# Row sends of token groups 5, 6 and 7 moved behind the early tiles' adds and gathers on GpSimd's queue

## The chip, the core and the metric

One core of a Trainium2 chip runs the kernel. The metric is the device time of one execution in microseconds; for the kernel before it is the median of three runs. TensorE (PE), VectorE (DVE), ScalarE (ACT), GpSimd (POOL) and SyncE (SP) each run their own instruction stream, and they meet in semaphores. SP and POOL also issue the DMAs: SP the plain ones, POOL the indirect ones, whose row addresses come from an index column.

## The reference, cut to what matters

```python
h = _layernorm(x) * (1 + ca) + sa
x = x + ga * _L0_attn_ref(h, ...)            # a gated scan over the sequence, then W_out
h = _layernorm(x) * (1 + cb) + sb            # 4096 tokens of 256 numbers
gate_scores = softmax(h @ Wg + bg)           # 8 experts
topk_scores, topk_idx = top_k(gate_scores, 2)
for e in range(8):                           # only the two chosen have a weight
    y = gelu(h @ W1[e] + b1[e]) @ W2[e] + b2[e]
    output = output + y * combine_w[..., e:e + 1]
x = x + gb * output
```

## The kernel before

The 4096 tokens are eight groups of 512 (g = 0 to 7). The first part, up to about 280 us, computes the first half of the layer for one group after another. For each group it then chooses every token's two experts and the two rows of a table in HBM, `disp_x`, to which the token goes. The table has one region of rows per expert. POOL carries the tokens there: `send(g, half)` issues four indirect DMAs, two for each of two blocks of 128 tokens, and each moves 128 rows of 264 numbers (L658). The sends of a group count on a semaphore of their own: `sent0` for groups 0 to 3, `sent4`, `sent5`, and `sent6` for groups 6 and 7 together.

The second part works through the experts in tiles of 256 table rows. A tile's rows are loaded by SP into the single buffer `xin`, with two plain DMAs (L469 and L465). PE turns them (L1136, the function `turn`), in the middle of the tile before. ACT and DVE split them into a high and a low half, `fh` and `fl`. PE multiplies with W1 (L1145) and, some steps behind, with W2 into `yb` (L1172). ACT makes the gelu (L958, L959), DVE its low half `hl` (L1622). At a tile's end DVE takes a column block out of `xin` (`columns`, L1387), after which SP may load the next rows, and makes the tile's result `ysb` in two halves (L1651). POOL then adds each half to the output with an indirect adding DMA (L700), and between the two it issues two gathers (L695) of the rows `gbr` that scale the next result.

Eight tiles run ahead of the loops over the experts, in straight code: the early tiles, i = 0 to 4 with expert 0 and i = 5 to 7 with expert 1. They start before all tokens have been sent, so their rows are bounded by how many tokens of expert 0 or 1 earlier groups have sent. SP therefore waits in two places before it loads rows. Ahead of tile 3's rows it waits for all eight sends of group 5 and then loads a bound into a register:

```python
if i == 3:
    e.wait_ge(S["second_bound"], 1)
    e.wait_ge(S["sent5"], SENT)       # SENT = 16 * 8
    bound(1)
...
early_load()
```

Ahead of the first rows of the loops, which are the ninth rows in all (here tile 8's), it waits for all sixteen sends of groups 6 and 7 (`e.wait_ge(S["sent6"], 2 * SENT)`) and loads two packed counts.

All of this order is written by hand; each engine executes its stream in the order in which it stands there. POOL's adds wait too: `add_first` for the tile's first result and for both adds of the tile before to have landed, `add_second` for the first add of its own tile to have landed. The adds' DMAs read and write the same output rows, so none may pass another.

Of the kernel before, what the change touches and what calls it, by code (L numbers as in the profile page):

```python
# [55 lines left out]
def build(nc, x, rms, split, W_K, W_ugg, W_out, Wg, bg, W1, b1, W2, b2, c, wmod, out):  # L56
    x_rows = x.rearrange("b s d -> (b s) d")
    out_rows = out.rearrange("b s d -> (b s) d")
    Xd = nc.dram_tensor("disp_x", (SPARE + 128, DW), F32, kind="Internal").ap()
# [6 lines left out]
    with ExitStack() as ctx:  # L66
        def sb(stack, name, shape, dt=F32):
            return stack.enter_context(nc.sbuf_tensor(name, shape, dt))

        h2all = sb(ctx, "h2all", [128, 4 * NG, DW])  # L70
# [32 lines left out]
        pos = sb(ctx, "pos", [128, 2, 4 * NG], I32)  # L103
# [103 lines left out]
        S = {name: ctx.enter_context(nc.semaphore("s_" + name)) for name in SEMAPHORES}  # L207
# [340 lines left out]
        def pool_program(e):  # L548
# [93 lines left out]
            def ln2_modulate_half(half):  # L642
                g = NG - 1
                b = g // 2
                e.wait_ge(S["x2_scaled_last"], half + 1)
                hv = h2all[:, 4 * g + 2 * half:4 * g + 2 * half + 2, 0:D]
                link(e, e.tensor_tensor(hv, hv, bc(mod(b, 4), 2), ALU.mult), "pool_own")
                e.tensor_tensor(hv, hv, bc(mod(b, 3), 2), ALU.add).then_inc(S["h2_ready_last"], 1)

            def send(g, half):  # L650
                name = "sent0" if g < 4 else "sent4" if g == 4 else "sent5" if g == 5 else "sent6"
                e.wait_ge(S["places_ready"], g + 1)
                e.wait_ge(S["weights_ready"], g + 1)
                e.wait_ge(S["pads_sent0"], 32)
                e.wait_ge(S["pads_zeroed"], 16 * (E + 2))
                for j in range(4 * g + 2 * half, 4 * g + 2 * half + 2):
                    for p in (pos[:, 0, :], pos[:, 1, :]):
                        e.indirect_dma_start(out=Xd, out_offset=bass.IndirectOffsetOnAxis(ap=p[:, j:j + 1], axis=0),  # L658
                                             in_=h2all[:, j, :], in_offset=None).then_inc(S[name], 16)

            for g in range(NG):
                if g == 0:
                    gate_wout(0)
                    ln1_modulate(1)
                beside(g, 0)
                gate_h(g)
                if g == 1:
                    token_columns()
                if g >= 3:
                    send(g - 3, 1)  # L670
                beside(g, 1)
                if g == NG - 1:
                    split_low(e, 0, 4)
                    split_low(e, 0, 5)
                if g + 2 < NG:
                    ln1_modulate(g + 2)
                if g >= 1:
                    ln2_modulate(g - 1)
                if g % 2 == 1 and g + 1 < NG:
                    gate_wout(g // 2 + 1)  # L680
                if g == 2:
                    e.wait_ge(S["pad_places"], 1)
                    e.wait_ge(S["pads_zeroed"], 16 * (E + 2))
                    pads_put(e, 0)
                if g >= 2:
                    send(g - 2, 0)
            g = NG - 1
            send(g - 2, 1)

            due, grow, to_registers, _, _ = counter(e, "pool", ("y_ready", "meta_copied", "y_sent0", "y_sent1", "gb_loaded"))  # L690

            def gather():
                due("meta_copied", 1)
                for j in range(2):
                    e.indirect_dma_start(out=gbr[:, j, :], out_offset=None, in_=modd.rearrange("b (n d) -> (b n) d", d=D),  # L695
                                         in_offset=bass.IndirectOffsetOnAxis(ap=xm[:, j, 5:6].bitcast(I32), axis=0))\
                        .then_inc(S["gb_loaded"], 16)

            def add(j):
                e.indirect_dma_start(out=out_rows, out_offset=bass.IndirectOffsetOnAxis(ap=tokb[:, j:j + 1], axis=0),  # L700
                                     in_=ysb[:, j, :], in_offset=None, compute_op=ALU.add)\
                    .then_inc(S["y_sent1" if j else "y_sent0"], 16)

            def add_first():
                due("y_ready", 1)
                due("y_sent0")
                due("y_sent1")
                add(0)

            def add_second():  # L710
                due("y_sent0", 16)
                add(1)
                grow("y_sent1", 16)
# [3 lines left out]
            for i in range(NE):  # L717
                if i == 0:
                    e.wait_ge(S["x2_stored0"], 16 * (NG // 2))
                    e.wait_ge(S["x2_stored1"], 16 * (NG // 2))  # L720
                if i in (2, 3):
                    send(g - 1, i - 2)
                if i in (4, 5):
                    send(g, i - 4)
                add_first()
                if i == 0:
                    ln2_modulate_half(0)
                    ln2_modulate_half(1)
                due("y_ready", 1)
                gather()  # L730
                add_second()

            e.wait_ge(S["pad_places"], 2)
            e.wait_ge(S["few_ready"], 1)
# [1031 lines left out]
        @block.gpsimd  # L1766
        def _(e):
            pool_program(e)
# [33 lines left out]
```

## Time and profile before

| what | value |
|---|---|
| median of 3 runs | 719.49 us (714.74 to 720.92) |
| the profiled execution's own time | 719.75 us |
| its span, first to last instruction | 717.6 us |
| PE busy | 676.3 us, 94% |
| DVE, ACT, POOL busy | 505.8, 415.9 and 397.4 us |
| mean granted TensorE clock | 0.985 |

The profile shows one execution, 719.75 us by its own time, of which 717.6 us lie between the first and the last instruction. Its times are microseconds from the first instruction. A busy share is an average over the whole program; what the change touches lies between 276 and 395 us.

### The profile page before, as it was taken

Reading aid. Unit: us, or ns where it says so; the run is one execution under the profiler, and the core shown is the slowest. Engines: PE = TensorE matmul, PEld = TensorE weight load, DVE = VectorE, ACT = ScalarE, POOL = GpSimd, SP = SyncE. Lnnn points to the kernel's source line nnn. Section 1 sums busy time; section 2 is a strip of 40 time slices with the busy share of each in tenths; the row PEclk is TensorE's granted clock in tenths of the full one; section 3 lists DMA queues with packets and bytes.
Section 4 is the critical chain, followed back from the end, with each engine's and each line's share of the span. In section 5 each row is a group of like instructions: output and inputs, shape, how many; then the busy total and the mean of one; then the engine's idle time right before and its main releaser. Section 6 shows DMA issues by size and latency. Waiting matters only on the chain.

```text
span 717.6 us, 16030 instructions
## 1 busy us (share of the span) xinstructions
PE 676.3 (94%) x4794; PEld 618.8 (86%) x4794; DVE 505.8 (70%) x1750; ACT 415.9 (58%) x1067; POOL 397.4 (55%) x316
## 2 busy tenths in 40 slices
PE   5699999999999999889989999999999999999993
PEld 2578888788888888889979999999999999999993
DVE  4969789999889887575855556558875575475552
ACT  4555665557564655475555656656666566475651
POOL 2065535787768467175764537347666355373533
PEclk9899999999999999899999999999999999999997
DMA  8370111302112422246534454566654654634433
GB/s 299 99 268 8 53 60 45 120 30 90 53 38 82 141 77 84 68 96 156 115 90 74 76 126 70 129 139 176 147 117 75 159 99 109 152 68 72 67 54 44
DMA packets 50219, 72.24 MB, mean 101 GB/s; under 512 B 5904, under 2 KB 42076, under 8 KB 50144
## 3 DMA queue, kind: packets, MB, share of 16 engines
q0 software_dynamic: 16384, 27.02, 20.7%
q1 hardware_dynamic: 33760, 44.32, 19.8%
q8 instruction: 34, 0.56, 0.3%
q14 instruction: 41, 0.34, 0.2%
HBM read 48.32 MB, written 23.01 MB: 99 GB/s over the span
## 4 chain that ended last, share of the span: by engine, by line
PE 69%; DVE 10%; DMA 9%; issue 6%; ACT 3%; POOL 2%; another core or an unknown queue 1%; SPq 0%; POOLq 0%; DVEq 0%; ACTq 0%
PE yb L1172 19%; PE mm L1036 19%; PE mm L1145 14%; PE yb L1061 6%; DMA out_x<-ysb,tokb 5%; PE yb L1145 2%; PE tp L1145 2%; PE tp L1136 2%; DMA gbr<-mod_rows,xm 2%; DMA h2all<-in_L_wmod 1%; PE mm L1152 1%; PE tp L1051 1%; DVE ytmp L1643 1%; DVE ysb L1651 1%; DVE hl L1622 1%
## 5 line engine op out<-in xcount | busy, mean ns | idle before, releaser
L700 POOL DMA_INDIRECT out_x<-ysb,tokb x68 | 110.5, 1625 | 170.6 <-DVE ysb L1651 121.7
L958 ACT ACTIVATE hh<-mm,vT 128x256 fp32r<-128x256 f32 (+1 forms) x222 | 105.7, 476 | 139.5 <-PE mm L1145 110.8
L1172 PE MATMUL yb<-SH,hh 128*128 128x256 f32 x528 | 152.9, 290 | 5.2 <-DVE hl L1622 3.0
L1172 PE MATMUL yb<-SH,hl 128*128 128x256 f32 x528 | 147.6, 280 | 0.7 <-issue 0.4
L1172 PE MATMUL yb<-SL,hh 128*128 128x256 f32 x528 | 147.5, 279 | 0.5 <-issue 0.5
L1622 DVE TENSOR_TENSOR hl<-mm,hh 128x256 fp32r<-128x256 f32 (+1 forms) x222 | 89.2, 406 | 73.9 <-ACT mm L959 62.2
L1145 PE MATMUL mm<-fh,SH 128*128 128x256 f32 x396 | 112.4, 284 | 3.8 <-DVE fl L1383 2.0
L1145 PE MATMUL mm<-fl,SH 128*128 128x256 f32 x396 | 110.9, 280 | 1.2 <-issue 1.2
L1145 PE MATMUL mm<-fh,SL 128*128 128x256 f32 x396 | 110.8, 280 | 0.1
L1036 PE MATMUL mm<-xh,WH 128*128 128x512 f32 x256 | 107.3, 419 | 2.0 <-DVE xl L1378 1.8
L1172 PEld LDWEIGHTS yb<-SH,hh 128*128 128x128 f32 x528 | 100.0, 189 | 7.5 <-DVE hl L1622 5.1
L1172 PEld LDWEIGHTS yb<-SL,hh 128*128 128x128 f32 x528 | 100.3, 190 | 0.8 <-issue 0.8
L1036 PE MATMUL mm<-xl,WH 128*128 128x512 f32 x256 | 100.9, 394 | 0.0
L1036 PE MATMUL mm<-xh,WL 128*128 128x512 f32 x256 | 100.9, 394 | 0.0
L1172 PEld LDWEIGHTS yb<-SH,hl 128*128 128x128 f32 x528 | 99.9, 189 | 1.0 <-issue 0.9
L959 ACT ACTIVATE mm<-mm,vT 128x256 f32<-128x256 f32 (+1 forms) x222 | 99.8, 449 | 0.0
L695 POOL DMA_INDIRECT gbr<-mod_rows,xm x72 | 72.9, 1013 | 22.0 <-issue 21.6
L1145 PEld LDWEIGHTS mm<-fh,SH 128*128 128x128 f32 x396 | 75.2, 190 | 5.9 <-issue 3.3
L1145 PEld LDWEIGHTS mm<-fh,SL 128*128 128x128 f32 x396 | 75.2, 190 | 1.4 <-issue 1.4
L1145 PEld LDWEIGHTS mm<-fl,SH 128*128 128x128 f32 x396 | 75.4, 190 | 0.6 <-issue 0.6
L658 POOL DMA_INDIRECT disp_x<-h2all,pos x64 | 62.5, 977 | 20.5 <-issue 17.1
L1036 PEld LDWEIGHTS mm<-xh,WH 128*128 128x128 f32 x256 | 48.8, 191 | 13.9 <-issue 2.4
(273 smaller groups left out, 1478.1 us busy)
## 6 DMA issues: line engine op xcount, KB each, us to landing
xin<-disp_x SPq DMA_DIRECT2D x72, 132.0 KB
wraw<-in_L_ffn_W SPq DMA_DIRECT2D x8, 1024.0 KB
h2all<-in_L_ffn_W SPq DMA_DIRECT2D x8, 1024.0 KB
xb<-in_L_attn_x SPq DMA_DIRECT2D x8, 512.0 KB, 7.1
out_x<-x2b SPq DMA_DIRECT2D x8, 512.0 KB
mb<-mod_rows SPq DMA_DIRECT2D x3, 768.0 KB, 6.2
wraw<-in_L_attn_W_ugg SPq DMA_DIRECT2D x1, 1536.0 KB, 12.0
gbr<-mod_rows,xm POOLq DMA_INDIRECT x72
```

What stands on the lines that cost most here:

```text
L658: e.indirect_dma_start(out=Xd, out_offset=bass.IndirectOffsetOnAxis(ap=p[:, j:j + 1], axis=0), in_=h2all[:, j, :], in_offset=None).then_in ...
L695: e.indirect_dma_start(out=gbr[:, j, :], out_offset=None, in_=modd.rearrange("b (n d) -> (b n) d", d=D), in_offset=bass.IndirectOffsetOnAx ...
L700: e.indirect_dma_start(out=out_rows, out_offset=bass.IndirectOffsetOnAxis(ap=tokb[:, j:j + 1], axis=0), in_=ysb[:, j, :], in_offset=None, ...
L958: e.activation(hh[:, f, c_], u, ACT.Gelu_apprx_tanh, bias=bias)
L959: e.activation(u, u, ACT.Gelu_apprx_tanh, bias=bias)\
L1036: i = e.matmul(mm[q][:, :], a[:, k, c0:c0 + 128], b[g % 2][:, k, :], start=(k == 0 and t == 0), stop=(k == 1 and t == 2))
L1051: i = e.transpose(tp[k][:, j * 128:(j + 1) * 128], xnb[:, j, k * 128:(k + 1) * 128], ident[:, :])
L1061: i = e.matmul(yb[j // 2][:, (j % 2) * D:(j % 2 + 1) * D], og[:, n % 2, j * 128:(j + 1) * 128], wog[(g // 2) % 2][:, hc, :], start=(hc == ...
L1136: i = e.transpose(rowsT[:, k, j * 128:(j + 1) * 128], xin[:, j, k * 128:(k + 1) * 128], ident[:, :])
L1145: i = e.matmul(bank(f, banks)[:, 0:TE], a[:, k, f * 128:(f + 1) * 128], b[:, k, :], start=(k == 0 and t == 0), stop=(k == 1 and t == 2))
L1172: i = e.matmul(yb[0][:, j * D:(j + 1) * D], a[:, f, j * 128:(j + 1) * 128], b[:, f, :], start=(f == 0 and j == 0 and t == 0), stop=(f == N ...
L1622: e.tensor_tensor(hl[:, f, w_], bank(f, banks)[:, w_], hh[:, f, w_].bitcast(F32), ALU.subtract)\
```

## The change

Four of group 5's eight sends stood on POOL's queue ahead of the first gather. They now stand one by one in the early tiles 0 and 1: one between the gathers and the second add of each of these tiles, and one behind that second add. The sends of groups 6 and 7 stood in fours ahead of the first add of tiles 2, 3, 4 and 5. They now stand in the same tiles behind the gathers: one ahead of the second add and three behind it. Nothing else differs; SP, PE, ACT and DVE keep their streams.

```diff
-            def send(g, half):
+            def send(g, half, part=slice(0, 4)):
...
-                for j in range(4 * g + 2 * half, 4 * g + 2 * half + 2):
-                    for p in (pos[:, 0, :], pos[:, 1, :]):
-                        e.indirect_dma_start(out=Xd, out_offset=bass.IndirectOffsetOnAxis(ap=p[:, j:j + 1], axis=0),
-                                             in_=h2all[:, j, :], in_offset=None).then_inc(S[name], 16)
+                j0 = 4 * g + 2 * half
+                for j, q in ((j0, 0), (j0, 1), (j0 + 1, 0), (j0 + 1, 1))[part]:
+                    e.indirect_dma_start(out=Xd, out_offset=bass.IndirectOffsetOnAxis(ap=pos[:, q, j:j + 1], axis=0),
+                                         in_=h2all[:, j, :], in_offset=None).then_inc(S[name], 16)
...
             g = NG - 1
-            send(g - 2, 1)
...
-                if i in (2, 3):
-                    send(g - 1, i - 2)
-                if i in (4, 5):
-                    send(g, i - 4)
                 add_first()
                 if i == 0:
                     ln2_modulate_half(0)
                     ln2_modulate_half(1)
                 due("y_ready", 1)
                 gather()
+                if i < 2:
+                    send(g - 2, 1, slice(2 * i, 2 * i + 1))
+                elif i < 6:
+                    send(g - 1 + (i - 2) // 2, i % 2, slice(0, 1))
                 add_second()
+                if i < 2:
+                    send(g - 2, 1, slice(2 * i + 1, 2 * i + 2))
+                elif i < 6:
+                    send(g - 1 + (i - 2) // 2, i % 2, slice(1, 4))
```

In the rows that follow, a line number is that of each kernel, so the gathers and adds move up by one line. `disp_x<-h2all,pos` is a send, `gbr<-mod_rows,xm` a gather, `out_x<-ysb,tokb` an add, and `x8` is a count of like instructions in a row.

POOL, from the end of the first part to tile 0's first add, in the kernel before:

```order
L637 TENSOR_TENSOR h2all<-h2all,mb 128x4x256
L640 TENSOR_TENSOR h2all<-h2all,mb 128x4x256
L658 DMA disp_x<-h2all,pos 34944x264 x8
L695 DMA gbr<-mod_rows,xm 128x256 x2
L700 DMA out_x<-ysb,tokb 4096x256
```

The same place in the changed kernel:

```order
L637 TENSOR_TENSOR h2all<-h2all,mb 128x4x256
L640 TENSOR_TENSOR h2all<-h2all,mb 128x4x256
L658 DMA disp_x<-h2all,pos 34944x264 x4
L694 DMA gbr<-mod_rows,xm 128x256 x2
L699 DMA out_x<-ysb,tokb 4096x256
```

Four of the eight sends have left this place, and the first two gathers stand four instructions earlier.

POOL, from tile 0's gathers to tile 2's first add, before (tile 0's second add and tile 1's first stand together as x2):

```order
L695 DMA gbr<-mod_rows,xm 128x256 x2
L700 DMA out_x<-ysb,tokb 4096x256 x2
L695 DMA gbr<-mod_rows,xm 128x256 x2
L700 DMA out_x<-ysb,tokb 4096x256
L658 DMA disp_x<-h2all,pos 34944x264 x4
L700 DMA out_x<-ysb,tokb 4096x256
```

The same place now:

```order
L694 DMA gbr<-mod_rows,xm 128x256 x2
L658 DMA disp_x<-h2all,pos 34944x264
L699 DMA out_x<-ysb,tokb 4096x256
L658 DMA disp_x<-h2all,pos 34944x264
L699 DMA out_x<-ysb,tokb 4096x256
L694 DMA gbr<-mod_rows,xm 128x256 x2
L658 DMA disp_x<-h2all,pos 34944x264
L699 DMA out_x<-ysb,tokb 4096x256
L658 DMA disp_x<-h2all,pos 34944x264
L699 DMA out_x<-ysb,tokb 4096x256
```

Group 5's last four sends stand around the second adds of tiles 0 and 1, the last of them behind tile 1's second add; group 6's first four have left the place ahead of tile 2's first add.

SP, the load of tile 3's rows with the waits of each instruction, the same in both kernels:

```order
L488 REGISTER_ALU
L473 TENSOR_LOAD boundi [waits s_second_bound,s_sent5,s_meta_copied,s_rows_turned]
L474 REGISTER_ALU
L475 REGISTER_ALU
L476 REGISTER_ALU
L458 ISA
L469 DMA xin<-disp_x 128x264
L458 ISA
L469 DMA xin<-disp_x 128x264
L391 DMA wraw<-in_L_ffn_W 128x8x256 [waits s_split_low2,s_split_low1]
```

Nothing moved on SP: the wait for `sent5` stands ahead of the two row loads and of the load of a weight matrix (W2 of expert 2).

## Rows read from the trace of the kernel before

**Rows 1.** The page: the chain that ended last, by engine.
```profile
PE 69%; DVE 10%; DMA 9%; issue 6%; ACT 3%; POOL 2%; another core or an unknown queue 1%; SPq 0%; POOLq 0%; DVEq 0%; ACTq 0%
```

**Rows 2.** Timeline of PE: start, duration; the turns of tile 3's and tile 8's rows.
```profile
327.78 0.60 PE L1136 MATMUL tp<-ident,xin 128*128 128x128 f32 x4
...
392.47 0.60 PE L1136 MATMUL tp<-ident,xin 128*128 128x128 f32 x4
```

**Rows 3.** Timeline of SP's queue: row loads for tiles 2, 3 and 8.
```profile
300.58 1.40 SPq L469 DMA_DIRECT2D xin<-disp_x  x2
...
317.22 0.97 SPq L469 DMA_DIRECT2D xin<-disp_x  x2
...
383.56 0.95 SPq L465 DMA_DIRECT2D xin<-disp_x  x2
```

**Rows 4.** Timeline of DVE: the columns and the first result at tile 1's end.
```profile
316.16 0.16 DVE L1387 TENSOR_REDUCE xm<-xin 128x16 f32<-128x16 f32 x1
...
317.14 0.48 DVE L1651 SCALAR_TENSOR_TENSOR ysb<-ytmp,wB,gbr 128x256 f32<-128x256 f32 x1
```

**Rows 5.** Timeline of POOL from tile 0's second add; in brackets idle before, releaser.
```profile
313.11 1.63 POOL L700 DMA_INDIRECT out_x<-ysb,tokb  x1 [0.30 <-issue]
317.91 1.75 POOL L700 DMA_INDIRECT out_x<-ysb,tokb  x1 [3.17 <-DVE ysb L1651]
319.97 1.44 POOL L695 DMA_INDIRECT gbr<-mod_rows,xm  x1 [0.30 <-issue]
321.72 0.98 POOL L695 DMA_INDIRECT gbr<-mod_rows,xm  x1 [0.30 <-issue]
325.97 1.62 POOL L700 DMA_INDIRECT out_x<-ysb,tokb  x1 [3.27 <-DMA out_x<-ysb,tokb]
327.90 1.02 POOL L658 DMA_INDIRECT disp_x<-h2all,pos  x1 [0.30 <-issue]
```

**Rows 6.** Timeline of POOL in the loops: a tile's two adds, with two gathers between them.
```profile
473.35 1.55 POOL L700 DMA_INDIRECT out_x<-ysb,tokb  x1 [3.40 <-DVE ysb L1651]
...
478.92 1.62 POOL L700 DMA_INDIRECT out_x<-ysb,tokb  x1 [1.42 <-DMA out_x<-ysb,tokb]
```

**Rows 7.** Timeline of POOL: a send that waited for scattered rows to land.
```profile
124.70 0.96 POOL L658 DMA_INDIRECT disp_x<-h2all,pos  x1 [2.80 <-DMA disp_x<-prem,prei]
```

**Rows 8.** DMA share in tenths, 300 to 306 us, 40 slices.
```profile
DMA  0000000000495632048894000000000000009989
```

**Rows 9.** Timeline of POOL: tile 5's two adds, with two gathers between them.
```profile
374.42 1.80 POOL L700 DMA_INDIRECT out_x<-ysb,tokb  x1 [4.09 <-DVE ysb L1651]
...
379.10 1.63 POOL L700 DMA_INDIRECT out_x<-ysb,tokb  x1 [0.30 <-issue]
```

**Rows 10.** Windows: stretch, length, busy PE PEld DVE ACT POOL, PEclk, DMA share.
```profile
287.00:290.60 3.60, 1.20 (x6) 0.74 (x5) 0.49 (x2) 0.22 (x1) 1.76 (x2) 0.89 0.81 227
290.60:296.60 6.00, 5.94 (x29) 5.94 (x29) 3.28 (x20) 4.95 (x16) 0.00 (x0) 0.50 0.21 20
...
298.10:312.75 14.65, 12.81 (x112) 12.40 (x111) 10.53 (x45) 10.18 (x25) 8.62 (x7) 1.00 0.18 33
...
366.57:381.11 14.54, 12.91 (x103) 11.90 (x102) 6.92 (x24) 7.94 (x21) 8.27 (x7) 1.00 0.36 87
```

**Rows 11.** Timeline of ACT in tile 0: two gelus and what they waited for.
```profile
286.40 0.47 ACT L958 ACTIVATE hh<-mm,vT 128x256 fp32r<-128x256 f32 x1 [4.44 <-remote]
...
290.69 0.48 ACT L958 ACTIVATE hh<-mm,vT 128x256 fp32r<-128x256 f32 x1 [3.47 <-remote]
```

**Rows 12.** Timeline of POOL: the last sends before tile 0's first gather.
```profile
281.76 0.96 POOL L658 DMA_INDIRECT disp_x<-h2all,pos  x1 [0.31 <-issue]
...
285.56 0.96 POOL L658 DMA_INDIRECT disp_x<-h2all,pos  x1 [0.30 <-issue]
286.83 0.98 POOL L695 DMA_INDIRECT gbr<-mod_rows,xm  x1 [0.30 <-issue]
```

**Rows 13.** DMA share in tenths, 282 to 292 us, 40 slices.
```profile
DMA  9400094000860007899999989999852553997794
```

## The prediction, made before the changed kernel had run

> **What bounds the kernel now.** I read the chain that ended last first: 69% of it is TensorE [rows 1]. Then I read PE's timeline through the early tiles, to see at which instructions PE can be made to wait for rows: the turns, where it needs the rows of the next tile in `xin`. In the kernel before it never waits there. Tile 3's rows are asked for at 317.22 us [rows 3], right behind VectorE's column reduction at 316.16 us [rows 4], and they are turned at 327.78 us [rows 2]. What such a load takes is seen at tile 2's rows: the issue begins at 300.58 us [rows 3], and the slices of the DMA share show two humps, the last of them over at 303.3 us [rows 8]. That is 2.7 us to the last byte; with an estimated 0.3 us for the semaphores, 3.0 us. So tile 3's rows lie ready for about 7.5 us before PE wants them. This reserve is what the change spends.
>
> **The sends of group 5.** SP may not ask for tile 3's rows before all eight sends of group 5 have landed, and the changed kernel issues the last of them behind tile 1's second add. I follow POOL's queue with the times of before. A send takes 1.27 us of the queue: from 281.76 to 285.56 us three of them pass [rows 12].
> - Tile 0's second add started at 313.11 us [rows 5]. One send now stands ahead of it: it starts at 314.4 and ends at 316.0 us.
> - Tile 1's first add must wait until that add has landed. Before, this took at most 3.2 us (314.74 to 317.91, and the releaser was VectorE's result, 317.14 plus 0.48 us) [rows 4, 5]. In the loops, with two gathers behind it, an add took 4.0 us to land (474.90 to 478.92) [rows 6]. With one send behind it I take 3.5 us: tile 1's first add runs from 319.5 to 321.3 us.
> - Two gathers follow, 3.0 us as before (319.66 to 322.70) [rows 5], and a send: 325.6 us. The second add waits for the first to land, 4.0 us behind 321.3, which is over by then; it ends at 327.5 us. The last send is issued by 328.8 us.
> - A scatter of rows into the same table let its waiter go 2.8 us after its issue [rows 7]. That row's transfer is far smaller than a send's 135 KB, and no row of before shows a wait for a send, so I take 2.8 us: all of group 5 has landed at 331.6 us.
> - SP then loads the bound into a register and issues: 0.9 us, as from the end of the columns at 316.32 to 317.22 us [rows 3, 4]. With the 3.0 us of the load the rows are there at 335.5 us.
>
> PE gets to the turn at 327.78 us as before, and now waits 7.7 us for it. The turn stands in the middle of PE's stream, so everything behind waits too; no later row load of the early tiles is free of this delay, since each starts from the columns of the tile before. The bounds: if tile 1's first add is not held (317.91 us) and a send lands in no time, the wait is 3.3 us; if the first add lands as late as it did before beside a 1 MB weight load (319.66 to 325.97, 6.3 us) [rows 5] and tile 0's second add takes 4.0 us, it is 9.9 us. That weight load itself now stands behind the same wait on SP's queue. It brings a weight of expert 2, for the loops, and I cost its delay at nothing; the work of the early tiles 3 to 7 covers it.
>
> By the Trainium skill (DMA: Bandwidth & Descriptors, "Anatomy of one DMA") a DMA that GpSimd issues takes about 2.0 us plus its bytes at 436 GB/s, for a send 2.3 us; the wait would then be 7.2 us. Its rules for kernel authors advise to issue a DMA early and to wait on it late, which speaks against this part of the change; the 7.5 us of reserve above are what issuing early has bought in this trace.
>
> **The clock behind the wait.** In tile 0 the trace has a stretch in which PE is nearly idle: 1.20 us busy in 3.60 us. Behind it 6.00 us run at a granted clock of 0.50, that is at 1.2 instead of 2.4 GHz, with PE busy throughout [rows 10]. These 6 us do the work of 3. A wait of 7.7 us with no matmul in it is a longer idle stretch than that one, so I add 3.0 us; 0 if the clock holds.
>
> **The sends of groups 6 and 7.** They make room ahead of the first adds and fill it behind the second ones. POOL does as much as before in each of these tiles, and it idles 4.09 us before tile 5's first add [rows 9]. Only one reader of them has a date: SP's load of tile 8's rows, which waits for all sixteen. The last three now follow tile 5's second add. One send ahead of that add moves it from 379.10 [rows 9] to 380.4 us, to 382.0 at its end; three sends bring 385.8, landing 388.6 us. SP then loads two counts where it loaded one bound: I estimate 1.5 us, and the rows are there at 393.1 us instead of about 386.6 (383.56 us plus 3.0 [rows 3]). PE turns them at 392.47 us [rows 2]: 0.6 us of waiting, between 0 and 2.5. The one send between gathers and second add costs the second add 0.3 us at most in tiles 1 to 5, since it runs while the first add lands (4.0 us, against 3.0 us of gathers and 1.27 of the send), and nobody waits for that.
>
> **What is freed.** The four sends that leave the end of the first part were issued from 281.76 to 286.52 us [rows 12]. In this time ScalarE stood 4.44 us before a gelu, released by a queue that the profile doesn't name, and then 3.47 us more [rows 11]; the DMA engines were near full from 286 to 289 us [rows 13], and PE lost 2.4 us of the 3.60 and then 3.0 us to the half clock [rows 10], 5.4 us in all. ScalarE's first wait ends as the last of these sends is issued, so it may well go with them. The second lies under transfers that stay: SP's 512 KB store of the first part's last group and tile 1's row load. Between nothing and 5.4 us I take half, 2.7 us. The two gathers that come 5 us earlier have no waiter before tile 0's end.
>
> **The sum.** 7.7 + 3.0 + 0.6 - 2.7 = 8.6 us. On the profiled execution's own 719.75 us this is 728.4 us; the median of the runs stands 0.3 us lower, at 719.49 us, so I predict 728 us. The three runs spread over 6 us, so under 1%, some 7 us, no change can be told from none.
>
> **Rivals.**
> - *Tile 0 is freed whole.* Without the moved sends ScalarE isn't held at all, PE passes 287 us without a gap and the clock stays up. Then 5.4 instead of 2.7 us come back: 725.4 us. For it: ScalarE's waits and the sends coincide. Against it: the DMA engines are fullest under the store, not under the sends. The Trainium skill (DMA: Bandwidth & Descriptors, "Queues, rings and completion order") has each DMA engine take turns between queue rows packet by packet, one row being the runtime's own for refills. By it a refill gets through sooner the fewer rows hold work, which supports this rival; which queue released ScalarE, the trace doesn't say.
> - *Not slower: the thinner sends free all early tiles.* If the waits of ScalarE and PE in tiles 1 to 6 come from sends in fours as well, spreading them wins there too. PE's idle time in the six windows from 298.10 to 381.11 us adds up to 6.9 us (1.8 in the first, 1.6 in the last) [rows 10]; with tile 0's 5.4 us it is 12.3 against 11.3 us of new waits: 718.5 us. It decides from 11.3 us up. Against it: the sends are as many, and part of this idle time is waiting of PE for VectorE and for turned rows, which sends don't touch.
> - *The wait at tile 3 is hidden.* If sends land at once and tile 2 runs longer, the turn isn't late; with the half of tile 0's relief and tile 8's 0.6 us: 717.4 us. Against it stand the 3.3 us that are left even at the lower bound.
> - *The long end.* A wait of 9.9 us, 3.0 us of clock, 2.5 us at tile 8 with nothing freed: 734.9 us.
>
> **How the numbers follow.** Forecast 55%, with a range of its own from 724 to 732 us; tile 0 freed whole 17%; all early tiles freed 10%; the wait hidden 5%; the long end 13%. The range of 8 in 10 leaves out the far half of the long end and what lies lowest in the two cases below 719 us: 717 to 734 us. Faster by over 1% (under 712.3 us) needs more than either of the low cases gives: 3%. Within 1% (up to 726.7 us) lie most of the first rival, nearly all of the two low cases and the lower quarter of the forecast: 42%. Slower 55%.
>
> **What would show it.** In the changed trace SP issues tile 3's rows about 15 us later behind tile 1's columns than before; PE stands several us ahead of the turn of tile 3's rows, inside tile 2, with the granted clock at 0.50 behind it; tile 8's rows are issued some 6 us later behind tile 7's columns; ScalarE's waits in tile 0 are shorter or gone. I am wrong if the last of group 5's sends lands before 328 us on this clock, if PE doesn't wait at that turn, or if tiles 0 to 6 lose more than 10 us of their idle time.

## The result, and the profile after

The changed kernel takes 725.98 us (median of 22 runs, 719.71 to 729.42), the kernel before beside it 719.89 us (22 runs, 713.83 to 723.08). The ratio is 1.0088 with an interval of [1.0063, 1.0112]: slower by 0.88%, about 6.3 us, and most of that interval lies under the 1% that I gave as no change. The profiled execution of the changed kernel took 728.86 us, with a span of 727.1 us and a mean clock of 0.981.

The page's chain after, which answers to [rows 1], has lost share on PE and gained it on POOL and DMA:

```profile
PE 65%; DMA 10%; DVE 9%; issue 7%; POOL 4%; ACT 3%; another core or an unknown queue 1%; SPq 0%; DVEq 0%; POOLq 0%; ACTq 0%
```

Where the time went is seen from turn to turn. I call stage k the stretch from the turn of tile k's rows to that of tile k+1's; its end is where PE can be made to wait for rows. Windows of the kernel before over its stages 0 to 7 (columns as in [rows 10], with GB/s at the end):

```profile
273.64:298.11 24.47, 22.01 (x136) 20.37 (x135) 14.09 (x46) 12.39 (x31) 12.52 (x11) 0.86 0.31 88
...
312.75:327.78 15.03, 14.14 (x123) 13.94 (x122) 11.15 (x49) 9.00 (x22) 7.49 (x6) 1.00 0.58 138
327.78:341.43 13.65, 12.48 (x113) 12.09 (x111) 6.99 (x33) 6.64 (x17) 9.59 (x9) 1.00 0.64 167
341.43:353.21 11.78, 11.24 (x96) 10.84 (x95) 10.13 (x37) 7.48 (x20) 8.82 (x8) 1.00 0.50 108
353.21:366.57 13.36, 12.58 (x102) 11.83 (x101) 8.91 (x38) 6.04 (x15) 10.54 (x10) 1.00 0.56 112
...
381.11:392.47 11.36, 11.36 (x103) 11.36 (x101) 6.06 (x21) 6.33 (x18) 5.36 (x4) 1.00 0.44 68
```

The same stages of the changed kernel, and three stretches inside them:

```profile
274.14:292.57 18.43, 18.43 (x135) 17.29 (x134) 13.92 (x46) 12.33 (x31) 8.63 (x7) 1.00 0.31 88
292.57:307.13 14.56, 12.68 (x113) 12.28 (x112) 10.45 (x44) 10.09 (x25) 8.52 (x7) 1.00 0.18 32
307.13:327.96 20.83, 14.62 (x123) 14.01 (x121) 11.52 (x51) 9.07 (x22) 11.08 (x10) 1.00 0.47 87
327.96:341.29 13.33, 13.33 (x111) 13.29 (x112) 7.19 (x32) 7.40 (x19) 6.13 (x5) 0.88 0.69 201
341.29:357.41 16.12, 12.88 (x97) 12.47 (x96) 11.46 (x41) 7.38 (x19) 10.18 (x9) 0.89 0.43 84
357.41:368.77 11.36, 11.36 (x102) 11.36 (x101) 7.62 (x32) 6.59 (x18) 7.82 (x8) 1.00 0.47 98
368.77:381.89 13.12, 11.96 (x102) 11.59 (x101) 6.46 (x22) 7.23 (x19) 8.57 (x8) 1.00 0.47 98
381.89:397.82 15.93, 13.48 (x102) 13.30 (x101) 6.13 (x22) 6.67 (x17) 10.60 (x9) 0.89 0.48 98
...
346.00:354.00 8.00, 6.49 (x42) 6.50 (x43) 6.83 (x19) 4.87 (x13) 4.20 (x3) 0.79 0.34 69
390.00:398.00 8.00, 5.99 (x38) 6.02 (x39) 3.81 (x15) 5.17 (x14) 5.38 (x4) 0.79 0.58 95
286.40:290.40 4.00, 4.00 (x36) 4.00 (x37) 2.02 (x12) 4.00 (x15) 0.00 (x0) 1.00 0.70 211
```

By the stages, after less before: -6.04, -0.08, +5.80, -0.32, +4.34, -2.00, -1.42 and +4.57 us, together +4.85. With the 0.50 us that stage 0 starts later, tile 8's rows are turned 5.35 us later. The spans differ by 9.5 us. The other 4.1 us lie in the loops, which the change doesn't touch; the runs of the kernel before alone spread over 9 us.

**Stage 0** has lost its gap. PE is busy in all of its 18.43 us at full clock, and in the 4.00 us from 286.40 PE and ACT never stop, where [rows 10] had 1.20 us of PE in 3.60. POOL issues nothing there. ACT's timeline, with idle before and releaser, answers to [rows 11] in its first three lines; the 3.00 us in the first of them cost PE nothing:

```profile
285.50 0.47 ACT L961 ACTIVATE hh<-mm,vT 128x256 fp32r<-128x256 f32 x1 [3.00 <-PE mm L1148]
...
286.22 0.47 ACT L961 ACTIVATE hh<-mm,vT 128x256 fp32r<-128x256 f32 x1
...
288.90 0.47 ACT L961 ACTIVATE hh<-mm,vT 128x256 fp32r<-128x256 f32 x1
...
346.06 0.60 ACT L885 ACTIVATE fh<-tp 128x512 fp32r<-128x512 f32 x1 [2.82 <-remote]
```

**Stage 2** ends in the wait for tile 3's rows. PE's timeline, against [rows 2] with no wait at either turn:

```profile
327.96 0.90 PE L1139 MATMUL tp<-ident,xin 128*128 128x128 f32 x3 [5.14 <-DMA xin<-disp_x]
...
347.51 0.39 PE L1148 MATMUL mm<-fh,SH 128*128 128x256 f32 x1 [2.79 <-DVE fl L1386]
...
392.01 0.36 PE L1175 MATMUL yb<-SH,hh 128*128 128x256 f32 x1 [2.45 <-DVE hl L1625]
...
397.82 0.60 PE L1139 MATMUL tp<-ident,xin 128*128 128x128 f32 x4
```

SP's queue, which answers to [rows 3]; the second line is the 1 MB weight load that stands behind the same wait:

```profile
325.13 0.97 SPq L469 DMA_DIRECT2D xin<-disp_x  x2
326.20 0.39 SPq L391 DMA_DIRECT2D wraw<-in_L_ffn_W  x1
...
391.60 0.95 SPq L465 DMA_DIRECT2D xin<-disp_x  x2
```

POOL's queue, which answers to [rows 5] up to 321.78 us; behind that the three sends at the end of tile 5:

```profile
308.88 1.63 POOL L699 DMA_INDIRECT out_x<-ysb,tokb  x1 [0.30 <-issue]
...
313.92 1.77 POOL L699 DMA_INDIRECT out_x<-ysb,tokb  x1 [2.12 <-DVE ysb L1654]
...
319.86 1.62 POOL L699 DMA_INDIRECT out_x<-ysb,tokb  x1 [0.30 <-issue]
321.78 0.98 POOL L658 DMA_INDIRECT disp_x<-h2all,pos  x1 [0.31 <-issue]
...
384.82 0.97 POOL L658 DMA_INDIRECT disp_x<-h2all,pos  x1 [0.30 <-issue]
386.10 0.96 POOL L658 DMA_INDIRECT disp_x<-h2all,pos  x1 [0.30 <-issue]
387.37 0.96 POOL L658 DMA_INDIRECT disp_x<-h2all,pos  x1 [0.30 <-issue]
```

DVE's timeline at tile 1's end, against [rows 4]:

```profile
310.56 0.16 DVE L1390 TENSOR_REDUCE xm<-xin 128x16 f32<-128x16 f32 x1
312.24 0.69 DVE L1646 TENSOR_TENSOR ytmp<-yb,b2e 128x512 f32<-128x512 f32 x1 [1.53 <-remote]
```

Tile 1's columns were done at 310.72 us, so SP asked for tile 3's rows 14.4 us behind them instead of 0.9. **Stages 4 and 7** are longer through something else. ACT stood 2.82 us before `fh` (above), so DVE's `fl` and PE were late at 347.51 us; in stage 7 DVE stood 3.66 us while the three last sends were issued, then ACT and PE were late:

```profile
388.34 0.69 DVE L1646 TENSOR_TENSOR ytmp<-yb,x2b 128x512 f32<-128x512 f32 x1 [3.66 <-remote]
```

I call such an idle time, which ends with "remote", or with "issue" where no work is missing, a hold. Around the ends of both waits of PE the mean clock is down: 0.79 over 8 us in each case.

### The profile page after: what moved, and what is told of

The parts are those of the page before. It is cut to its first block, busy times and chain, and to the rows that moved or that the text cites. A ratio compares the mean times of both kernels' runs of the same rounds, so it can differ in the third digit from the quotient of the medians.

```text
span 727.1 us, 16044 instructions
## 1 busy us (share of the span) xinstructions
PE 677.9 (93%) x4794; PEld 621.1 (85%) x4794; DVE 504.0 (69%) x1750; ACT 416.1 (57%) x1067; POOL 397.5 (55%) x316
## 4 chain that ended last, share of the span: by engine, by line
PE 65%; DMA 10%; DVE 9%; issue 7%; POOL 4%; ACT 3%; another core or an unknown queue 1%; SPq 0%; DVEq 0%; POOLq 0%; ACTq 0%
PE yb L1175 19%; PE mm L1039 19%; PE mm L1148 13%; PE yb L1064 6%; DMA out_x<-ysb,tokb 6%; DMA gbr<-mod_rows,xm 2%; PE tp L1139 2%; PE yb L1148 2%; PE tp L1148 2%; POOL gbr L694 1%; POOL out_x L699 1%; PE tp L1054 1%; DVE ytmp L1646 1%; DVE ysb L1654 1%
## 5 line engine op out<-in xcount | busy, mean ns | idle before, releaser
L1064 PE MATMUL yb<-wog,og 128*128 128x256 f32 x256 | 60.5, 379 | 0.0
```

What stands on the lines that cost most here:

```text
L1064: i = e.matmul(yb[j // 2][:, (j % 2) * D:(j % 2 + 1) * D], og[:, n % 2, j * 128:(j + 1) * 128], wog[(g // 2) % 2][:, hc, :], start=(hc == ...
```

## The experiments

After the result I held this account, A in the expectations: the change costs what PE waits for group 5's last send, and what ACT and DVE are held by sends that stand in a row behind the second adds; tile 0's relief comes from the four sends leaving it. Each ratio is against the kernel before on the same chip, with its interval.

**The sends or the late gathers in tile 0?** The kernel before, with the first two gathers ahead of group 5's last four sends:

```diff
-            send(g - 2, 1)
...
             gather()
+            send(g - 2, 1)
             for i in range(NE):
```

> The kernel before with tile 0's first two gathers ahead of group 5's last four sends instead of behind them; every send is still issued before tile 0's first add. If the sends themselves hold ScalarE in tile 0: ScalarE's waits last until the sends are through (some 289 us), tile 0 takes 24 us as before, 718 to 721 us in all. If it was the late gathers that held it: tile 0 takes 18 to 19 us and the time falls by 5 to 6 us, to 714 us.

Ratio 0.9983 [0.9952, 1.0013]; stage 0 lasts 23.71 us. Its ACT timeline and its POOL timeline:

```profile
290.06 0.47 ACT L958 ACTIVATE hh<-mm,vT 128x256 fp32r<-128x256 f32 x1 [7.26 <-issue]
```

```profile
283.72 0.95 POOL L694 DMA_INDIRECT gbr<-mod_rows,xm  x1 [0.30 <-issue]
284.97 1.00 POOL L658 DMA_INDIRECT disp_x<-h2all,pos  x1 [0.30 <-issue]
...
288.82 0.96 POOL L658 DMA_INDIRECT disp_x<-h2all,pos  x1 [0.30 <-issue]
```

The gathers are early and ACT is still held, now until 0.3 us behind the last send. So it isn't the late gathers; it is the sends, or the row of issues that they are a part of.

**Only groups 6 and 7 moved.** The changed kernel with group 5's sends back:

```diff
             g = NG - 1
+            send(g - 2, 1)
...
-                if i < 2:
-                    send(g - 2, 1, slice(2 * i, 2 * i + 1))
-                elif i < 6:
+                if 2 <= i < 6:
                     send(g - 1 + (i - 2) // 2, i % 2, slice(0, 1))
```

(and the same behind the second add)

> Group 5's last four sends go back ahead of the first gather; groups 6 and 7 stay as in the changed kernel. Theory A (SP's wait for group 5's last send is what PE waits for at the turn of tile 3's rows, and four more sends in tile 0's time cost that tile 6 us): the 5.1 us wait at that turn is gone, tile 0 lasts 24 us again instead of 18.4, and what the sends of groups 6 and 7 do in tiles 4 to 8 stays; 3 to 5 us over the kernel before, 723 to 725 us. Theory B (the wait at that turn comes from a row load slowed by other transfers, not from the order of the sends): the wait stays in part, and the time is at least the changed kernel's 726 us.

Ratio 1.0026 [0.9996, 1.0057]. Stage 0 is slow again (23.82 us), PE doesn't wait at the turn of tile 3's rows, and stages 4 and 7 stay long: 16.32 and 17.76 us. The interval takes in no change at all. DVE's timeline in stage 7:

```profile
387.57 0.69 DVE L1643 TENSOR_TENSOR ytmp<-yb,x2b 128x512 f32<-128x512 f32 x1 [5.14 <-remote]
```

**Only group 5 moved.** The changed kernel with the sends of groups 6 and 7 back in fours ahead of the first adds:

```diff
+                if i in (2, 3):
+                    send(g - 1, i - 2)
+                if i in (4, 5):
+                    send(g, i - 4)
                 add_first()
...
-                elif i < 6:
-                    send(g - 1 + (i - 2) // 2, i % 2, slice(0, 1))
```

(and the same behind the second add)

> Only group 5's last four sends move; groups 6 and 7 stand ahead of the first adds as before. Theory A: tile 0 lasts 18.4 us as in the changed kernel, PE waits about 5 us at the turn of tile 3's rows with a half clock behind it, tiles 4 to 8 are as before (no wait of 2.8 us at tile 4's start, none of 2.5 us in tile 7's end); about the time of before, 718 to 722 us. A theory that lays the loss on group 5 alone: no better than the changed kernel, 725 to 727 us.

Ratio 1.0020 [0.9993, 1.0047]: tile 0's relief and the wait nearly pay for each other. PE's timeline:

```profile
330.44 1.12 PE L1139 MATMUL tp<-ident,xin 128*128 128x128 f32 x4 [5.97 <-DMA xin<-disp_x]
```

The two halves add up to 0.46%, the whole is 0.88%, and the intervals of the halves are 0.6% wide.

**Group 5's four sends all in tile 0**, between its gathers and its second add:

```diff
-                if i < 2:
-                    send(g - 2, 1, slice(2 * i, 2 * i + 1))
-                elif i < 6:
+                if i == 0:
+                    send(g - 2, 1)
+                elif 2 <= i < 6:
```

(behind the second add group 5's sends go, as in the first half of this edit)

> All of group 5's last four sends stand between tile 0's gathers and its second add, so that they have landed some 12 us earlier than in the changed kernel; the rest as there. Theory A: SP issues tile 3's rows within 4 us of tile 1's columns, the wait at the turn is gone, tile 0 stays at 18.4 us: 5 to 7 us under the changed kernel, 719 to 721 us. Theory B: the row load is as slow as before and PE still waits over 3 us: 723 to 726 us.

Ratio 1.0061 [1.0038, 1.0083], not the gain that I expected. The time, 725.58 us, lies where theory B had it, but without the wait that B needs: PE doesn't wait for rows at 327.82 us, and stage 0 is short (18.63 us), but stage 2 lasts 21.42 us. ACT's timeline in it:

```profile
314.38 0.47 ACT L959 ACTIVATE hh<-mm,vT 128x256 fp32r<-128x256 f32 x1 [5.27 <-remote]
```

Four sends and an add ran from 306.77 to 313.56 us, and ACT stood until 0.8 us behind them. The hold of tile 0 is gone, and a longer one stands where the four sends went.

**Group 5 early.** Its sends as early as their rows exist: two ahead of group 6's last modulation, four where six to eight stood, and the last two around tile 0's second add. Groups 6 and 7 as before the change (the edit is against the kernel before, with the `part` of `send` as in the change):

```diff
+                if g == NG - 1:
+                    send(g - 2, 0, slice(0, 2))
...
-                if g >= 2:
+                if 2 <= g < NG - 1:
                     send(g - 2, 0)
             g = NG - 1
-            send(g - 2, 1)
+            send(g - 2, 0, slice(2, 4))
+            send(g - 2, 1, slice(0, 2))
...
                 gather()
+                if i == 0:
+                    send(g - 2, 1, slice(2, 3))
                 add_second()
+                if i == 0:
+                    send(g - 2, 1, slice(3, 4))
```

> Group 5's eight sends: two in GpSimd's idle time of 5 us ahead of group 6's last modulation, four where six to eight stood, the last two around tile 0's second add; groups 6 and 7 stand ahead of the first adds as in the kernel before. Theory A and C (C: ScalarE and VectorE, held by a queue that the profile does not name, get on about when GpSimd's unbroken run of DMAs ends): tile 0 lasts 18 to 19 us, no wait at the turn of tile 3's rows, tiles 3 to 6 as before: 714 to 717 us. Theory B (that wait does not hang on the last send of group 5): PE still waits over 3 us there, 719 us or more.

Ratio 0.9949 [0.9920, 0.9977], 716.82 us: faster than both kernels. SP's and PE's timelines:

```profile
313.71 0.97 SPq L469 DMA_DIRECT2D xin<-disp_x  x2
```

```profile
324.45 0.60 PE L1143 MATMUL tp<-ident,xin 128*128 128x128 f32 x4
```

Tile 3's rows are asked for over 10 us ahead of the turn, which waits for nothing, and stage 0 lasts 18.45 us. But stage 2 is 17.80 us, with a new hold of ACT at 310.20 us (3.45 us).

**Group 5 early, groups 6 and 7 as in the change** (against the kernel above):

```diff
-                if i in (2, 3):
-                    send(g - 1, i - 2)
-                if i in (4, 5):
-                    send(g, i - 4)
                 add_first()
...
+                elif 2 <= i < 6:
+                    send(g - 1 + (i - 2) // 2, i % 2, slice(0, 1))
                 add_second()
...
+                elif 2 <= i < 6:
+                    send(g - 1 + (i - 2) // 2, i % 2, slice(1, 4))
```

> The changed kernel with group 5's eight sends placed early (as in e5_g5_early), so that SP no longer waits for them; groups 6 and 7 stay as changed. Theory A: of the changed kernel's time only the 5.1 us wait at the turn of tile 3's rows and the half clock behind it go, 6 to 7 us: 718 to 720 us, 3 to 5 us above e5_g5_early. If groups 6 and 7 cost nothing where they stand now, it equals e5.

Ratio 0.9977 [0.9952, 1.0003]. Against the changed kernel's 1.0088 only the place of group 5's last six sends differs: 1.1%, some 8 us, is what the wait at tile 3's rows and what follows it cost. With groups 6 and 7 in fours the same difference is 1.0020 less 0.9949: 0.7%, 5 us. Against the kernel above, the late placing of groups 6 and 7 costs 0.28%, 2 us, which the intervals don't tell from nothing.

**A pause on POOL's queue.** The kernel above, with a wait for the tile's own second add ahead of the three sends:

```diff
                 elif 2 <= i < 6:
+                    e.wait_ge(S["y_sent1"], 16 * (i + 1))
                     send(g - 1 + (i - 2) // 2, i % 2, slice(1, 4))
```

> The kernel e7_g5_early_late67 with one wait more: in tiles 2 to 5 GpSimd waits until the tile's second add has landed before it issues the three sends behind it, so its run of DMAs is broken for about 3 us. Theory C: no wait of ScalarE or VectorE on the unnamed queue longer than 1.5 us in tiles 3 to 8, no 2.5 us stop of PE at the starts of tiles 5 and 8: 4 to 8 us under e7, 711 to 715 us. Rival D (it is the bytes of three sends in a row that hold them, broken run or not): waits of 2 to 4 us stay, and the time is that of e7 within 2 us.

Ratio 1.0042 [1.0020, 1.0064], 4 us above the kernel without the pause, which neither C nor D had. ACT is still held (3.46 us, up to 364.12 us), and the later sends make tile 8's rows late. PE's timeline:

```profile
392.51 1.11 PE L1144 MATMUL tp<-ident,xin 128*128 128x128 f32 x4 [2.62 <-DMA xin<-disp_x]
```

This is the wait that I had priced at 0.6 us for the change. Here PE came to the turn at 389.89 us, 8 us earlier than in the changed kernel, while SP could ask for the rows only at 388.10 us.

**The pause ahead of the fours** (group 5 early, groups 6 and 7 as before the change):

```diff
+                if 2 <= i < 6:
+                    e.wait_ge(S["y_sent1"], 16 * i)
                 if i in (2, 3):
                     send(g - 1, i - 2)
```

> The kernel e5_g5_early with one wait more: in tiles 2 to 5 GpSimd waits until both adds of the tile before have landed before it issues the four sends that stand ahead of the first add. Theory C: waits of ScalarE on the unnamed queue in tiles 3 to 6 get shorter, PE's idle time there falls from some 4 us to 2: 711 to 714 us. Rival D: as e5_g5_early, or slower by what the later sends delay the first adds, 714 to 718 us.

Ratio 0.9987 [0.9955, 1.0019]. POOL now stands still for 4.14 us ahead of the sends; ACT is held behind them all the same. POOL's and ACT's timelines:

```profile
324.70 1.00 POOL L658 DMA_INDIRECT disp_x<-h2all,pos  x1 [4.14 <-DMA out_x<-ysb,tokb]
```

```profile
331.83 0.47 ACT L967 ACTIVATE hh<-mm,vT 128x256 fp32r<-128x256 f32 x1 [3.70 <-remote]
```

So a break ahead of the sends doesn't free ACT. POOL's run behind it was seven issues long, up to 334.02 us, and the hold ended inside it, 0.4 us behind the first add; theory C, by which ACT and DVE get on about when such a run ends, isn't borne out.

**Single sends, and the fours once more.** Group 5 early, groups 6 and 7 one send at a time: ahead of the first add, between the gathers, ahead of the second add, behind it (`one(k)` issues the k-th of a tile's four):

```diff
-                if i in (2, 3):
-                    send(g - 1, i - 2)
-                if i in (4, 5):
-                    send(g, i - 4)
+                one(0)
                 add_first()
...
-                gather()
+                gather(lambda: one(1))
...
+                one(2)
                 add_second()
...
+                one(3)
```

> The best placing so far (group 5 early, its last two sends around tile 0's second add), but the sixteen sends of groups 6 and 7 go one at a time: one ahead of a tile's first add, one between its two gathers, one ahead of its second add, one behind it. No two sends follow each other inside a tile; from one tile to the next there are at most two in a row with no other DMA between. GpSimd's work is the same, and the last of group 7's sends goes behind tile 5's second add, as in the changed kernel less two. If it is sends in a row that hold ScalarE and VectorE (theory D), the holds of 2.5 us and more in tiles 2 to 7 are gone and the time is 2 to 4 us below that of the placing with four ahead of each first add (ratio 0.989 to 0.992 against the kernel before). If a hold comes from any unbroken stretch of GpSimd's DMAs, whatever their kind (theory E), holds stay as many as with fours, and the time is within 2 us of it, or above it where the singles push the second adds later (0.994 to 0.999). Either way tile 8's rows may come up to 1 us later than PE wants them.

> The best placing so far once more, on the same chip and beside the singles: two of group 5's last six sends ahead of group 6's last modulation, two ahead of tile 0's first gather, two around tile 0's second add; groups 6 and 7 in fours ahead of the first adds of tiles 2 to 5, as before the change. Expected: 0.995 against the kernel before, between 0.992 and 0.998, with holds of ScalarE near the fours in tile 2 and later. Under theory D the singles are 2 to 4 us below it, under theory E within 2 us or above.

Singles: 0.9967 [0.9935, 0.9998], 718.35 us; fours: 0.9927 [0.9894, 0.9960], 716.26 us. The gain of the early placing repeats, and the singles don't add to it. Their ACT timeline:

```profile
339.44 0.47 ACT L969 ACTIVATE hh<-mm,vT 128x256 fp32r<-128x256 f32 x1 [2.25 <-remote]
...
369.33 0.60 ACT L893 ACTIVATE fh<-tp 128x512 fp32r<-128x512 f32 x1 [2.86 <-remote]
382.62 0.60 ACT L893 ACTIVATE fh<-tp 128x512 fp32r<-128x512 f32 x1 [3.56 <-remote]
```

So theory D, that only sends in a row hold, falls too. What fits is theory E, that any stretch of POOL's DMAs can hold, of whatever kind, and no order of the same sends that I tried was free of holds.

## Why the prediction was right in size and wrong in parts

The forecast of 728 us stands against a measured 725.98, inside its own range of 724 to 732. The sum came out near because misses of both signs cancelled, which is luck; "slower by over 1%", which I gave 55%, didn't come.

- **The wait at tile 3's rows: mechanism right, size 5.1 instead of 7.7 us.** With tile 0 shorter, all of POOL's queue and PE moved up by 5.6 us. On that shifted clock PE came to the turn 0.7 us later than before (DVE was held 1.53 us ahead of tile 1's `ytmp`); the last send was through 0.4 us earlier than I reckoned, since tile 1's second add waited for nothing; from the end of that send's issue at 322.76 us to SP's load at 325.13 are 2.37 us where I had 3.7; and the load took 2.8 instead of 3.0 us. These are the 2.6 us. With the 0.9 us that I gave SP, the send had landed 1.5 us behind the end of its issue, 2.4 us behind the start; the trace records the last update of its semaphore at 324.23 us. The 2.8 us taken from a small scatter [rows 7], which I counted from the end of the issue, was the term mis-sized most. From the figures of the Trainium skill (DMA: Bandwidth & Descriptors, "Anatomy of one DMA") an estimate for such a send is 2.3 us, which is near the 2.4 us of this trace if it is counted from the start of the issue.
- **The clock behind it: 1.6 instead of 3.0 us.** Stage 3 runs 13.33 us at a mean of 0.88, so 0.12 of them are lost. Two more such losses, which the sum had no term for, stand behind the waits in stages 4 and 7: 0.21 of 8 us, 1.7 us, each.
- **Tile 0: freed whole.** 6.0 us come back, not 2.7. I split ScalarE's two waits between the sends and the transfers under them; with the sends gone PE loses nothing to either, though SP's 512 KB store and the row load stayed. The first rival had this right, and the run with the gathers moved rules the late gathers out as the cause.
- **Groups 6 and 7: the step that failed.** I priced their new place at 0.6 us at tile 8's rows and at nothing else; of the later second adds I wrote that "nobody waits for that". Tile 8's rows, issued at 391.60 us, were there when PE came at 397.82 us, and PE waited for nothing. But in two kernels with this placing, the changed one and the one with group 5 back, stages 4 and 7 are 4.3 to 6.4 us longer than before, through holds. It isn't fixed: with group 5's last four sends all in tile 0 they last 13.24 and 14.75 us, 1.5 and 3.4 us more than before, and with group 5 early 10.79 and 13.46 us, 1.0 us less and 2.1 us more. By the ratios the placing costs between 0.26% (moved alone, not told from nothing) and 0.68% (1.0088 less 1.0020), 2 to 5 us. I had looked for holds only where the change takes sends away, and not where it puts them.
- **Sum by the stages of one profile:** -6.0 in stage 0, +5.8 in stage 2, -0.1 in stage 1 and +5.2 in stages 3 to 7, in all +4.9 up to the turn of tile 8's rows, against my +8.6 for the whole.
- **The rival in which thinner sends free all early tiles** fell in the change and again with the singles: sends spread thinner still hold.

What stays open is what makes a hold. The prediction spoke of a queue that the profile doesn't name, and in its first rival it followed the Trainium skill (DMA: Bandwidth & Descriptors, "Queues, rings and completion order") to a refill from the runtime's own queue row that gets through late. The DMA view of the changed kernel from 342 to 347 us, around the hold that ends at 346.06 us, doesn't bear that out; by queue, with packets, MB and share of 16 engines, it has one line:

```profile
q0 software_dynamic: 288, 0.54, 45.4%
```

These are POOL's own indirect DMAs. The profile's page lists two instruction queues besides, q8 and q14, and neither has a packet there, so unless a record is missing no refill ended this hold.

The trace's records of semaphore updates show what did end it. The `fh` copy of ACT waits for an update that the last matmul of the turn makes. The turn is over at 341.89 us in PE's timeline, its update is recorded at 346.04 us, and ACT starts at 346.06 us. It isn't alone: nine updates for matmuls that ended from 338.72 to 344.72 us are recorded from 340.19 to 346.27 us, in their order and 1.5 to 4.2 us late. At the hold of DVE in stage 7 the update comes at 388.32 us, 3.0 us behind its matmul, and in the kernel before both waits of ScalarE in tile 0 ended with updates of PE (recorded at 286.38 and 290.67 us, for matmuls that ended at 283.63 and 284.31 us). Of 140 updates of PE in the changed kernel from 275 to 400 us that can be matched with a matmul, 94 fall due in POOL's stretches of DMA issues, and 45 of these come over 0.5 us late; of the 46 others 2 do, by 0.73 us at most, and 42 come within 0.02 us of the end that the profile models for the matmul. So what ACT or DVE lacks at a hold that ends with "remote" is a semaphore update of PE, and not an instruction; each of the 53 such holds of 1.4 us and more between 268 and 400 us in the twelve profiles ends with one. Why these updates are late while POOL issues, the runs don't show.

The price of a hold isn't fixed by the placing either: the fours, profiled twice, took 96.27 and 100.40 us from the turn of tile 1's rows to that of tile 8's. One profile of a stage is therefore good to some 4 us, and what the placings of groups 6 and 7 differ by rests on the ratios alone.

## What to carry to other kernels

Before a producer's step moves later, look for its last reader with a date and count that reader's reserve; here 7.5 us of it were spent and 5 more, and the version that took the same sends out of the busy place by moving them earlier kept the relief without the wait (0.9949 and 0.9927). When moving work away from a place frees other engines there, expect it to hold them where it lands, and price that place from the same rows. Where a wait ends with "remote", look up whose semaphore it waits for, and when the update came. Judge a cost of 2 us by ratios over runs, since one profile of a stage can be off by twice that.

## What the runs showed of the hardware

- The semaphore updates of PE's matmuls come late while POOL issues indirect DMAs: up to 4.16 us in the changed kernel and 6.4 us in the kernel before, between 275 and 400 us. In the loops of the changed kernel, with two adds and two gathers to a tile, it is 1.6 us at most.
- The holds shown here last 2 to 7 us and end within a microsecond of the end of one of POOL's issues: at the 5.27 us hold 0.8 us behind the last of a stretch, at the 7.26 us hold 0.3 us, at the 3.66 us hold of DVE with it (388.34 against 388.33 us), and at the 3.70 us hold 0.4 us behind an add with two gathers still to come.
- The same ACT instruction, the `fh` copy in stage 2, was held 3.4 to 3.6 us in five profiles of four kernels, with two gathers, a send and an add issued ahead of it (up to 310.20, 310.38, 310.42, 310.77 and 311.38 us). In the changed kernel, whose POOL issues the same at nearly the same time, ACT was idle 2.02 us before it; PE's update came 1.5 us behind the turn there, and 2.8 to 3.0 us behind it in the five.
- After a wait of 5.14 us without a matmul the granted clock was 0.50, that is 1.2 GHz, from 327.96 to 331.20 us, and 0.88 as a mean over the 13.33 us of the stage; in the 8 us around the ends of waits of 2.79 and 2.45 us the mean was 0.79 each time.
